# Text sums split otherwise between TensorE and VectorE, with couplings, a negation and gate logits moved

## The diff under test

It moves the couplings of the image queries one gap forward, ahead of the reduction to `S`, and GpSimd's query decays ahead of its first solving step. The negation of image chunk 1 is made on ScalarE before the image queries are copied. The router's gate column and the logits that the largest is taken from are read from PSUM and not from the copy `lg`. Of the 8 text chunks, TensorE summed 6 in two groups (4 halved, 2 whole); it now sums 3, halved, in one group. VectorE reduces the other 5: chunks 3 and 4 in gaps of chunks 5 and 6, chunks 5 to 7 after the last one. Three `hidden` activations go ahead of the decays of chunks 3 and 4.

```diff
-SUMS = (((0, 4), (4, 7)), ((0, 4), (4, 6)))
+SUMS = (((0, 4), (4, 7)), ((0, 3),))
-POOL_PLAN = (5, 1, 2, 2, 1, 1, 2, 0)
+POOL_PLAN = (5, 1, 3, 0, 1, 1, 2, 0)
-OUTPUTS_AT = {}
+OUTPUTS_AT = {3: (5, 1), 4: (6, 1)}
...
             for n in range(DOWN_BEFORE):
                 down(n)
-                if n == LATE_SUMS_BEHIND:
-                    output_sums(1, 1)
...
             cells(0, 0)
+            negated_values(0, 1)
             queries(0)
             gates(1)
             keys(1)
...
             for c in range(CHUNKS[0]):
+                if c > 1:
+                    negated_values(0, c)
                 if c:
-                    negated_values(0, c)
                     decay(0, c)
...
-            ahead = {1: [lambda: squares(1, 0)], 2: [lambda: hidden(0)]}
+            ahead = {1: [lambda: squares(1, 0)], 2: [lambda: hidden(0)], 3: [lambda: hidden(5), lambda: hidden(6)],
+                     4: [lambda: hidden(E)]}
...
-                      3: [lambda: hidden(5), lambda: hidden(6), lambda: hidden(7)], 4: [lambda: hidden(E)],
-                      5: [lambda: sums(1, 0)], 7: [lambda: sums(1, 1)]}
+                      3: [lambda: hidden(7)],
+                      5: [lambda: sums(1, 0)]}
...
             value_weights(1)
+            query_decays(0)
             solve = solving(0, 2)
             for part in solve[:POOL_AHEAD]:
                 part()
-            query_decays(0)
...
+                raw = bank[LOGITS_BANK[i]][0:s, LOGITS:LOGITS + 16 * n].rearrange("p (h e) -> p h e", h=n)
                 def gate():
-                    dve.tensor_copy(z9[i][:, :, E:E + 1], lg[i][:, :, E:E + 1]).then_inc(dve_z9, 1)
+                    dve.tensor_copy(z9[i][:, :, E:E + 1], raw[:, :, E:E + 1]).then_inc(dve_z9, 1)
                 def less_largest():
-                    dve.tensor_tensor(z9[i][:, :, 0:E], lg[i][:, :, 0:E], top8[i][:, :, 0:1].to_broadcast(shape),
+                    dve.tensor_tensor(z9[i][:, :, 0:E], raw[:, :, 0:E], top8[i][:, :, 0:1].to_broadcast(shape),
...
-            spread(query_couplings(0), [(0, 2, 4)] * C)
+            spread(query_couplings(0), [(0, 2, 3)] * C)
```

More of the change, by code:

```diff
@@ L84 @@
 DOWN_BEFORE = 7
-LATE_SUMS_BEHIND = 2
 EARLY = (2, 4)
@@ L1493, in step @@
                     return part
+                raw = bank[LOGITS_BANK[i]][0:s, LOGITS:LOGITS + 16 * n].rearrange("p (h e) -> p h e", h=n)
                 def logits():
                     dve.wait_ge(pe_router, i + 1)
-                    dve.tensor_copy(lg[i][:], bank[LOGITS_BANK[i]][0:s, LOGITS:LOGITS + 16 * n].rearrange("p (h e) -> p h e", h=n)
-                                    [:, :, 0:E + 1]).then_inc(dve_lg, 1)
+                    dve.tensor_copy(lg[i][:], raw[:, :, 0:E + 1]).then_inc(dve_lg, 1)
                 def largest(part):
```

## The program it belongs to

```python
h = concat([patches @ W + b + pos, txt], axis=1)      # 36 image tokens, 32 text tokens, width 256
x = layernorm(h)
q, k = l2norm(x @ Wq), l2norm(x @ Wk); v = x @ Wv     # 16 heads of 16
alpha, beta = sigmoid(x @ Wg + bg), sigmoid(x @ Wb + bb)
for t in range(68):                                   # the recurrence, per item and head
    S = alpha[t] * (S - beta[t] * (S @ k[t]) k[t]^T) + beta[t] * v[t] k[t]^T
    o[t] = S @ q[t]
h = h + o @ Wout
x = layernorm(h); logits = x @ router_w               # 8 experts, the best 2 taken
h = h + routed(x) + sigmoid(x @ gate_w) * shared(x)
```

## Baseline

| what | value |
|---|---|
| time, median of 3 (range) | 120.96 us (120.72 to 122.5) |
| profiled execution | 121.73 us, span 119.9 us on the core shown |
| busy: TensorE, VectorE, GpSimd, ScalarE | 80%, 70%, 52%, 33% of the span |
| chain that ended last | TensorE 52%, GpSimd 14%, DMA 12%, VectorE 9% |
| TensorE's idle time ended by GpSimd's `read` | 10.6 us |
| negation on ScalarE (L931), mean of 16 | 259 ns |

### One profiled run, no edit

How to read it: one execution, slowest core, us unless ns; L and a number is a source line. 1 busy time by engine, 2 the same in 40 slices (tenths; PEclk the granted TensorE clock), 3 DMA queues, 4 the chain that set the end, 5 groups by cost and what they waited for, 6 DMA issues and landing times.

```text
span 119.9 us, 3193 instructions; the slowest of 8 cores (117.9 to 119.9 us)
## 1 busy us (share of the span) xinstructions
PE 96.0 (80%) x1240; PEld 90.0 (75%) x1240; DVE 83.7 (70%) x220; ACT 39.2 (33%) x115; POOL 62.0 (52%) x112
## 2 busy tenths in 40 slices
PE   6968999888530009989999995896999998999960
PEld 6956888778430019979999995795999997999840
DVE  1003388879997999999878999989997134743440
ACT  4000372687923364134131465312200201722000
POOL 3000135169999999986976909978893001000000
PEclk9999999999999555899999999999999999999999
DMA  3987000000029999970000000700000010000001
GB/s 80 207 256 237 6 0 5 0 8 0 5 93 213 268 287 355 284 268 0 0 0 0 8 0 22 201 0 0 5 0 0 5 49 0 0 0 0 0 5 44
DMA packets 3578, 8.73 MB, mean 73 GB/s; under 512 B 620, under 2 KB 2540, under 8 KB 3308
## 3 DMA queue, kind: packets, MB, share of 16 engines
q1 hardware_dynamic: 2444, 7.17, 20.8%
q10 hardware_dynamic: 1120, 1.37, 4.3%
HBM read 8.25 MB, written 0.28 MB: 71 GB/s over the span
## 4 chain that ended last, share of the span: by engine, by line
PE 52%; POOL 14%; DMA 12%; DVE 9%; issue 7%; ACT 1%; SPq 1%; POOLq 0%; DVEq 0%
PE bank L441 37%; DMA patch_room<-w_patch 6%; PE bank L686 6%; DMA wq_room<-comb_d 5%; PE bank L736 4%; POOL qk_prod L1098 4%; POOL read L1182 2%; DVE S L1463 1%; DMA comb_d<-comb 1%; PE bank L561 1%; POOL pool_room L381 1%; POOL X L1138 1%; DVE prod L1438 1%; POOL read L1189 1%; SPq L408 1%
## 5 line engine op out<-in xcount | busy, mean ns | idle before, releaser
L441 PE MATMUL bank<-read,cst 128*128 128x128 f32 (+2 forms) x140 | 18.4, 296 | 11.6 <-POOL read L1189 10.6
L441 PEld LDWEIGHTS bank<-read,cst 128*128 128x128 f32 x140 | 17.9, 211 | 12.1 <-issue 11.3
L1182 POOL TENSOR_TENSOR read<-S,qdec 128x512 f32<-128x512 f32 x16 | 18.4, 1153 | 2.3 <-DVE S L1463 2.2
L1087 POOL TENSOR_TENSOR rstd<-vare,minus_half 72x2 f32<-72x2 f32 (+1 forms) x4 | 2.5, 626 | 24.2 <-DVE vare L1284 24.2
L1463 DVE TENSOR_REDUCE S<-terms 128x128 f32<-128x640 f32 x16 | 13.1, 816 | 0.3
L918 ACT ACTIVATE terms<-S,gam 128x128 f32<-128x128 f32 x15 | 8.0, 531 | 14.0 <-DVE S L1463 14.0
L1444 DVE TENSOR_REDUCE W<-prod 128x32 f32<-128x544 f32 x16 | 11.5, 716 | 1.1 <-ACT prod L931 0.7
L736 PE MATMUL bank<-mean_w 128*128 128x128 f32 x68 | 10.6, 312 | 1.1 <-DVE mean_w L1254 1.1
L1456 DVE TENSOR_TENSOR terms<-W,bank 128x512 f32<-128x512 f32 x16 | 10.8, 678 | 0.4 <-DVE W L1434 0.3
L1438 DVE TENSOR_TENSOR prod<-S,bank 128x512 f32<-128x512 f32 x15 | 10.2, 683 | 1.2 <-ACT bank L952 0.9
L441 PE MATMUL bank<-x,wu 128*128 128x144 f32 (+1 forms) x80 | 10.6, 285 | 0.5 <-DVE patch_room L1587 0.5
(11 more groups left out here) (152 smaller groups left out, 185.2 us busy)
## 6 DMA issues: line engine op xcount, KB each, us to landing
wu<-w_up SPq DMA_DIRECT2D x1, 2048.0 KB, 10.6
wd<-w_down SPq DMA_DIRECT2D x1, 2048.0 KB, 17.2
wq_room<-comb_d SPq DMA_DIRECT2D x1, 648.0 KB, 5.6
patch_room<-w_patch ACTq DMA_DIRECT2D x2, 256.0 KB, 4.7
wsu<-w_shared_up SPq DMA_DIRECT2D x1, 512.0 KB, 11.2
patch_room<-patches SPq DMA_DIRECT2D x3, 144.0 KB, 5.8
wq_room<-w_qkvg ACTq DMA_DIRECT2D x1, 320.0 KB, 8.8
wq_room<-w_qkvg SPq DMA_DIRECT2D x1, 256.0 KB, 9.2
```

What stands on the lines that cost most here:

```text
L441: mm = pe.matmul(dst, l, r, start=(n == 0), stop=(n == len(pairs) - 1))
L1182: pool.tensor_tensor(read_slots(i, c)[:, 0:DH], S[:, g].rearrange("p r j -> p j r").unsqueeze(3).to_broadcast(shape), qdec[i][:, c].unsque ...
```

## On the chip

Slower: a run takes 1.5% more time than it did.

The changed kernel took 123.28 us (median of 4 runs, 122.81 to 123.53), the kernel before 121.34 beside it: a ratio of 1.0152, 95% interval 1.0108 to 1.0197. On another chip the same two gave 1.0205 (1.0182 to 1.0228). The change costs 1.5 to 2%.

What follows compares the result with a forecast made beforehand. TensorE and VectorE run nearly level at the text sums, and the turning would wait for VectorE. Later turning 1.2, negation 0.75, gate column -0.45 sum to +1.5 us, so 122.4 us, in 8 of 10 cases 120.5 to 123.9.

Steps and rivals of the forecast that it cites:

- the later turning: Before the text heads: three more VectorE reductions of 0.80 us each delay the turning to 93.5 us, 1.2 us later.
- the negation: Ahead of the image queries: it pushes their copy by 1.2 us; text keys' copy, awaited by GpSimd, about 0.75 us late.
- are one long TensorE chain that moves with it: Text tokens' experts behind the turning move with its 1.2 us delay; most of the 4.57 us taken off becomes waiting.
- The gate column: In routing: copying 72x2 elements from PSUM takes 0.15 us against 0.60, which gives back 0.45 us.
- The couplings and the earlier `hidden` activations: Couplings gain little, as GpSimd leads there; hidden activations ahead of decays save a TensorE wait that the weights' DMA returns.

## Review

### Why the range held, and which step of the prediction failed

The forecast was 122.4 us, 1.4 above the 120.96 then known; the time was 123.28, 1.9 above its partner of 121.34. The direction was right and the range (120.5 to 123.9) held the time, but the sum lacked its largest term. That it came out so near is in part luck. It put the turning of the text heads (the first TensorE work on the finished text read-outs) 1.5 us later, where the medians of all cores show 0.92, and it put nothing for the stretch behind the turning, which grew by 1.17; the first error took off half of the second.

**The main cause is the new split of the text sums, and the larger part of it is TensorE's clock.** With the split put back and all other moves kept, the kernel was at 1.0023 (0.9976 to 1.007) of before, and the split alone on the kernel before cost 1.3 to 1.5% (123.49 us by all its runs against 121.64). With the whole change in place and unused matmuls in TensorE's waits, the ratio fell from 1.0152 to 1.0043 (1.0018 to 1.0069). So about 1.1 of the 1.5% are the clock, and about 0.4% are the later turning and all the rest. These two ratios come from two chips. Pairs on one chip, which also differ in the negation, give 0.9% (123.49 to 122.36 us) and 1.3% (123.54 to 121.88), on either side of it.

**The step that failed** was that the text tokens' experts behind the turning "are one long TensorE chain that moves with it". The chain moved and also grew. Before, TensorE was busy all of the 4 us ahead of 94 us; after, for 1.47 us, as it had handed over 4.57 us of sums and waited for VectorE. Then its granted clock fell: a mean of 0.64 from 94 to 98 us on the slowest core, where the output projection took 1.91 us and not 1.05. From the turning to the normalised text tokens it took 9.5 to 9.8 us on 5 of 8 cores, and 8.14 on the other 3 and on all cores before. Over all profiles, 18 of 32 cores had this in the four that had the new split and no unused matmuls, and none of 32 in the four that had the old split or unused matmuls. The kernel ends with its slowest core, so a fall on some cores is enough. Of the other 14 cores, 6 had a low stretch at about 86 to 91 us instead, where TensorE still waits for VectorE: it cost nothing there, and the slower matmuls filled the wait (2.95 to 3.14 busy us in the 4 ahead of the turning). The remaining 8 had no more busy time in those 4 us than most that fell (1.47 or 1.48 us) and kept their clock; what decides between them and the 18 was not found. The Trainium skill ("TensorE: Matmul & The Clock Gate", Part 1: The HAM clock gate) says that the throttled state is the default and that activity releases it; the traces agree in that the clock fell to 0.64 behind a stretch with 1.47 busy us of 4 and stayed at 1.00 behind one with 3.29, though a core with 1.48 kept it too. The same part says that the moment at which the clock is released varies from run to run; that 5, 4, 4 and 5 of eight cores paid in the four profiles shows a like spread for the fall.

**The later turning was named rightly and sized too high.** Forecast: three reductions of 0.80 us each, the last read-out 2.4 us later, 1.2 of slack used up, the turning 1.2 us later by the split alone and 1.5 in all. Measured, in medians of all cores: the last read-out 1.99 us later, of which 0.34 came from upstream and 1.65 from the split, and the turning 0.92 later, as 1.1 us of slack were used up. A reduction between chunks moved the next `terms` by 0.73 us (from 0.58 to 1.31 us behind the weighting), since part of it overlaps with the next operation. And the last chunk's `prod`, which had taken 1.13 us while GpSimd weighted an expert beside it, took 0.69 at its new time.

**The negation** did delay GpSimd: forecast 0.75 us, measured 0.66 at the key products and 0.68 at TensorE's first sums. It also reached the turning: in two pairs of kernels, each pair on one chip, the one with the negation in its old place began the turning 0.54 and 0.77 us earlier, with the unused matmuls once on the one side and once on the other. Its share of the time was not resolved. With TensorE kept busy, the kernel with the negation in its old place was at 1.0061 (1.0022 to 1.01) of before, and with the early negation at 1.0043 (1.0018 to 1.0069), on two chips; the changed kernel alone differs by 0.5% between chips.

**The gate column** was right: its copy was forecast to fall from 0.60 us to 0.15, and took 0.14. The store of the expert weights was only 0.22 us late although the first sums were 0.68 late; the difference, 0.46, matches the 0.45 forecast.

**The couplings and the earlier `hidden` activations** were not run by themselves. With the split put back, they, the negation and the gate column together were at 1.0023 of before, so no large gain hides in them, as forecast. TensorE's wait of 1.2 us ahead of 74.3 us is gone, and it waits for the first weighted expert from 78.2 to 80.2 us instead.

### What to carry to other kernels

Before work is taken off TensorE, ask what it will do in that time. Where it would wait for another engine just ahead of a chain that sets the end, add to the sum that this chain may run at the lower clock for some us, and look at all cores: here 9 of 16 paid 1.4 to 1.7 us in the two profiles of the changed kernel. If the wait can't be removed, unused matmuls in it may give most of the loss back (here 1.5% became 0.4%). Work handed to an engine with a serial chain costs nearly its full duration (here 0.73 of 0.80 us for a reduction between chunks).

### What the runs showed of the hardware that was not expected

- The clock fell after a stretch in which TensorE was not idle but about a third busy (1.47 us of 4 us, its longest wait 2.53 us), not only after a long idle time, and it did so on 18 of 32 cores that ran nearly the same schedule.
- A copy of 72x2 elements from SBUF took 0.60 us on VectorE while GpSimd was multiplying out a read-out, and ended when that operation did (68.90 and 68.88 us). The copy of the same column for the text tokens (128x1), with GpSimd idle, took 0.13, and the 72x2 copy from PSUM with GpSimd busy 0.14. The Trainium skill ("VectorE: DVE Perf Modes", Why PSUM operands drop a tier) says that the fast mode of such a copy needs both SBUF read ports and that a PSUM operand rules it out; the three durations fit a wait for a port, which no run here tested by itself.
- On the slowest core of the kernel with the split alone and of the one with unused matmuls the granted clock was 0.81 from 112 to 118 us, between the two levels, while TensorE was busy throughout. In all six experiments cores 4 to 7 were below full there (0.81 to 0.87) and at 0.81 from about 73 to 78 us, whatever the edit, and cores 0 to 3 at 1.00 from 112 to 118. In the first profiles of the kernel before and of the changed one, from another chip, all cores were at 1.00 in both stretches.
